# Writing the table rows of a token tower in the merged stage, in DMAs of 80 and of 7 partitions

**Profiler page.** One profiled execution on the slowest core, in us unless ns is written; L12 is line 12 of the kernel. 1 busy time (PEld: TensorE's weight loads), 2 busy tenths in 40 slices (PEclk: granted clock), 3 DMA queues, 4 the chain that ended last, 5 costly groups with the idle time before them and its releaser, 6 DMA issues. The chain is left out here.

```text
span 639.4 us, 12875 instructions
## 1 busy us (share of the span) xinstructions
PE 579.2 (91%) x4582; PEld 500.1 (78%) x4582; DVE 414.7 (65%) x816; ACT 331.6 (52%) x793; POOL 335.4 (52%) x197
## 2 busy tenths in 40 slices
PE   4999979999999999993899989999999999999980
PEld 4988645777777775663688978999999999999980
DVE  2344556777777774771367624888888888888840
ACT  4666235544445543670233316666766777766730
POOL 4566054322444350430122370788888888888744
PEclk9999979999999999995599979999999999999995
DMA  7449300000000000011100024567666776666211
GB/s 266 133 137 295 136 1 1 2 2 1 0 0 0 0 0 2 20 60 54 10 22 26 26 53 151 166 168 177 185 190 193 192 189 186 178 171 169 37 18 13
DMA packets 49906, 58.00 MB, mean 91 GB/s; under 512 B 33616, under 2 KB 42256, under 8 KB 47824
## 3 DMA queue, kind: packets, MB, share of 16 engines
q1 hardware_dynamic: 13480, 49.43, 23.0%
q0 software_dynamic: 34304, 7.99, 9.3%
q10 hardware_dynamic: 2088, 0.13, 0.4%
HBM read 50.23 MB, written 7.06 MB: 90 GB/s over the span
## 5 line engine op out<-in xcount | busy, mean ns | idle before, releaser
L1503 POOL DMA_INDIRECT y_out<-f_y,f_ids_out x48 | 113.8, 2372 | 29.0 <-issue 16.2
L910 POOL DMA_INDIRECT got<-table,ids x48 | 88.6, 1846 | 33.4 <-PE psum L1270 16.9
L344 POOL TENSOR_TENSOR b_kblk<-b_kT,s_headmask 96x1536 f32<-96x1536 f32 x15 | 41.7, 2780 | 86.7 <-ACT b_kT L517 86.7
L1316 PE MATMUL psum<-d_hi,f_hid_hi 128*87 128x192 f32 (+1 forms) x288 | 73.3, 254 | 0.0
L1316 PE MATMUL psum<-d_lo,f_hid_hi 128*87 128x192 f32 (+1 forms) x288 | 72.5, 252 | 0.0
L1316 PE MATMUL psum<-d_hi,f_hid_lo 128*87 128x192 f32 (+1 forms) x288 | 72.3, 251 | 0.0
L1290 PE MATMUL psum<-f_x_hi,gu_hi 128*128 128x260 f32 x192 | 64.4, 336 | 0.7 <-ACT f_gate L1382 0.7
L1440 DVE TENSOR_TENSOR gu_lo<-gu_raw,gu_hi 128x768 fp32r<-128x768 f32 x60 | 56.2, 957 | 6.0 <-ACT gu_hi L1346 5.4
L1346 ACT ACTIVATE gu_hi<-gu_raw 128x768 fp32r<-128x768 f32 x60 | 50.3, 838 | 17.5 <-PE psum L1316 17.5
L1461 DVE TENSOR_TENSOR f_hid<-f_gate,psum 128x260 f32<-128x260 f32 x96 | 40.6, 424 | 28.2 <-PE psum L1290 23.2
L1290 PE MATMUL psum<-f_x_lo,gu_hi 128*128 128x260 f32 x192 | 54.5, 284 | 0.0
(11 more groups left out here) (183 smaller groups left out, 1603.8 us busy)
## 6 DMA issues: line engine op xcount, KB each, us to landing
gu_raw<-expert_gu_in SPq DMA_DIRECT2D x16, 1536.0 KB, 8.6
d_raw<-expert_d_in SPq DMA_DIRECT2D x16, 576.0 KB, 6.9
a_raw<-patches_in SPq DMA_DIRECT2D x16, 512.0 KB, 4.2
y_out<-d_base SPq DMA_DIRECT2D x20, 78.0 KB
table<-rows SPq DMA_DIRECT2D x16, 87.0 KB
a_tok_w<-tok_w_in SPq DMA_DIRECT2D x1, 768.0 KB, 4.5
got<-table,ids POOLq DMA_INDIRECT x48, 7.1
y_out<-f_y,f_ids_out POOLq DMA_INDIRECT x48, 6.7
```

The source lines that it names most:

```text
L344: eng.tensor_tensor(kblk[par][:, m, :, 0:HH * PATCHES].rearrange("p b (h k) -> p b h k", h=HH), kT[:, m, :, 1:SEQ].unsqueeze(2).broadcast_ ...
L910: nc.gpsimd.indirect_dma_start(out=t["got"][p][0:n, b, :], out_offset=None, in_=table, in_offset=bass.IndirectOffsetOnAxis(ap=t["ids"][p][ ...
L1316: last = nc.tensor.matmul(down_b[b][0:n, :], xt[:, f, slots], wt[:, f, :], start=(f == 0 and i == 0), stop=(f == FET - 1 and i == 2), skip ...
L1503: nc.gpsimd.indirect_dma_start(out=out, out_offset=bass.IndirectOffsetOnAxis(ap=ids_out[p][0:n, b:b + 1], axis=0), in_=y[p][0:n, b, :], in ...
```

**Timings so far.**

| what | value |
|---|---|
| time, median of 3 runs | 641.04 us (640.23 to 642.8) |
| the profiled execution's own time | 641.25 us |
| its span in the profile | 639.4 us |
| TensorE busy | 579.2 us, 91% |
| VectorE busy | 414.7 us, 65% |
| ScalarE busy | 331.6 us, 52% |
| GpSimd busy | 335.4 us, 52% |
| DMA | 58.00 MB, mean 91 GB/s |

**Task.**

```python
h = h + attention(layernorm(h))
x = layernorm(h).reshape(n, d)                   # n = 32 * 65 = 2080, d = 192
scores = jax.nn.sigmoid(x @ gate_weight.T)       # 16 experts
topk_score, topk_ids = jax.lax.top_k(scores.T, 260)
xg = x[topk_ids]
out = silu(xg @ Wg.T) * (xg @ Wu.T) @ Wd.T       # per expert
out = out * topk_score[..., None]
y = zeros.at[topk_ids].add(out)
shared = silu(x @ Ws_g.T) * (x @ Ws_u.T) @ Ws_d.T
return h + y + shared
```

**Change tried.** The table is written in the merged stage alone, once the scores are in `rows`. SyncE issues six DMAs: for each of the three tile groups, partitions 0 to 79, and then for each the remaining 7 (6 in the last group). Each takes whole rows of 272 values for all eight chunks. The 24 DMAs of the LN2 stage and the three on ScalarE's queue are gone, and GpSimd waits for six DMAs in place of 27.

```diff
--- before.py
+++ after.py
@@ -51,6 +51,7 @@
 JT = -(-CT // TP)
 LAST = CT - (JT - 1) * TP
 LISTS = JT * CHUNKS
+EVEN = 80
 IDMID = 1040
 FIRST_AT, TURN_AT, LISTS_AT, SLOT_IDS_AT = 31, 35, (41, 44), 1
 EPS = 1e-5
@@ -719,7 +720,7 @@
             nc.gpsimd.tensor_tensor(t["d_lo0"], t["d_raw0"], t["d_hi0"].bitcast(FP32), ALU.subtract)
 
 
-def table_stage(nc, t, a, table):
+def table_stage(nc, t, a):
 
     with ExitStack() as ctx:
         def sb(name, shape, dt=FP32):
@@ -740,16 +741,6 @@
 
         def cols(x, c):
             return x[:, :, c * CT:(c + 1) * CT]
-
-        @block.sync
-        def _(sp):
-            for c in range(CHUNKS):
-                sp.wait_ge(s("row_ready"), c + 1)
-                for j in range(JT):
-                    n = TP if j < JT - 1 else LAST
-                    at = c * CT + j * TP
-                    sp.dma_start(table[at:at + n, 0:SCORE],
-                                 rows[0:n, j * CHUNKS + c, 0:SCORE]).then_inc(t["table_out"], 16)
 
         @block.tensor
         def _(pe):
@@ -948,6 +939,13 @@
 
         @block.sync
         def _(sp):
+            sp.wait_ge(s("score_rows"), 1)
+            at = table.rearrange("(g t) r -> t g r", t=CT)
+            for low, high in ((0, EVEN), (EVEN, TP)):
+                for j in range(JT):
+                    n = min(high, CT - j * TP)
+                    sp.dma_start(at[j * TP + low:j * TP + n, :, :],
+                                 rows[low:n, j * CHUNKS:(j + 1) * CHUNKS, :]).then_inc(t["table_out"], 16)
             for n in range(WIDE * WJ):
                 sp.wait_ge(s("base_ready"), n + 1)
                 sp.dma_start(out[n * TT:(n + 1) * TT, :], base[n % 2][:, :]).then_inc(t["base_out"][n % 2], 16)
@@ -1066,12 +1064,6 @@
             act.wait_ge(s("scores_turned"), 1)
             nc.scalar.activation(rows[:, :, SCORE:ROW], turn_b.rearrange("p (i e) -> p i e", e=E),
                                  ACT.Identity).then_inc(s("score_rows"), 1)
-            act.wait_ge(s("score_rows"), 1)
-            at = table.rearrange("(g t) r -> t g r", t=CT)
-            for j in range(JT):
-                n = TP if j < JT - 1 else LAST
-                nc.scalar.dma_start(at[j * TP:j * TP + n, :, SCORE:ROW],
-                                    rows[0:n, j * CHUNKS:(j + 1) * CHUNKS, SCORE:ROW]).then_inc(t["table_out"], 16)
             for c in range(WIDE + 1):
                 for u in range(WJ):
                     if c < WIDE:
@@ -1175,7 +1167,7 @@
             for c in range(WIDE):
                 for f in range(FST):
                     if c == WIDE - 1 and f == FST - 1:
-                        pool.wait_ge(t["table_out"], 16 * JT * (CHUNKS + 1))
+                        pool.wait_ge(t["table_out"], 16 * 2 * JT)
                         gather(0)
                     hidden(c, f)
             gather(1)
@@ -1567,7 +1559,7 @@
                 t["xn_" + kind] = sb(dense, "xn_" + kind, [DP, DK, TOK], FP32R)
                 t["shared_" + kind] = sb(dense, "shared_" + kind, [DP, 2, DK, FS], FP32R)
             t["rows"] = sb(dense, "rows", [TP, LISTS, ROW])
-            table_stage(nc, t, a, table)
+            table_stage(nc, t, a)
             middle_stage(nc, t, a, table, out)
         parts(ctx, 1)
         expert_stage(nc, t, a, table, out)
```

**Forecast.** The prediction took SyncE's table DMAs at the LN2 stage's end, idling TensorE, and the low clock behind them as the limit: 641.0 - 9.5 (pause) - 9.5 (clock) = 622.0 us, range 617 to 630.

**Outcome.** Run time went down by 3.6%.

| | before | after |
|---|---|---|
| median time | 640.85 us (the 3 runs above and one more) | 618.22 us (617.1 to 619.6, 4 runs) |
| ratio to before, 95% interval | | 0.9643 (0.9614 to 0.9672) |
| span of the profiled execution | 639.4 us | 616.0 us |

The kernel is 22.6 us faster. Of the page of the kernel after, here are the busy share of TensorE, its granted clock and the DMA share, in 40 slices of 15.4 us.

A forecast was written before the change was run, and what follows sets the result against it.

The forecast's parts named there:

- The pause: End of LN2 stage: without SyncE's last six table DMAs the merged stage can start about 9.5 us earlier.
- The clock: Merged stage, first limit-search rounds: full clock carries on, eight intervals take 11.2 instead of 22.3 us; 9.5 us counted.
- ScalarE's hold: Early merged stage: TensorE's 2.49 us wait for ScalarE, held 9.11 us by three DMA issues, goes; not counted again.
- The added writes: Merged stage: SyncE's 2.27 MB from about 290 us run at 310 GB/s, landing in 8 us before the first base store.
- The way to the other side: Merged stage: writes at 59 GB/s hold base stores, ScalarE and TensorE for 25 us, giving 647 us; chance of slower 0.03.

**Why the prediction was right.**

**The main cause.** SyncE's tile writes went out at 57 to 59 GB/s, with a DMA share of 0.18 to 0.19, and could not keep up with the LN2 stage. The stage's end waited 10 us for their issue while nothing computed, and the idle time took TensorE's clock from 1.00 to 0.50, where it stayed for more than 20 us of the next stage. The change ends both. From 640.9 us, moving the three score DMAs from ScalarE to SyncE alone gave 638.6 us, keeping TensorE at work through the pause besides, with filler matmuls whose results are not used, gave 627.0 us, and the whole change, without the pause, gives 618.2 us. In this order ScalarE's release is worth 2.3 us (1.1 to 3.2), the clock 11.6 us, the pause 8.8 us.

**The pause: 9.5 us were forecast.** The merged stage begins 10.4 us earlier. Of these 0.7 us are not credited to the change: ScalarE's last work of the LN2 stage ends at 287.8 us before and 287.1 us after, and over all kernels of this study it ends between 286.2 and 288.4 us. The rest, 9.7 us, agrees, as do the 8.8 us between the kernel with fillers and the changed one.

**The clock: 9.5 us were forecast, and this was the term that was too small.** The mechanism was right. The prediction gave the first eight intervals between the rounds of the limit search the mean of the later ones, 1.40 us, and took off 1.6 us for extra work in the first. Measured, the eight intervals take 11.0 us instead of 22.3, a gain of 11.3 us, where 9.5 us were put down. The first is 2.08 us long, but the others are 1.27 to 1.29 us, shorter than that mean, since no output tile is computed between them. The ninth interval was at the low clock before as well (2.32 us, 1.46 after), which adds 0.9 us. So the term is 12.1 us, and the whole gain 22.6 us instead of 19.0.

**ScalarE's hold: it was put at 2.5 us, inside the clock's term.** In the kernel before that is right (2.3 us, by the kernel with only the three score DMAs moved). But it was not seen that, had these DMAs stayed with ScalarE, the new writes would have made the hold far dearer. With the three score DMAs put back on ScalarE's queue the changed kernel took 636.3 us: beside the new writes they held ScalarE for 14.6 us, TensorE stood idle for 12.1 us and lost its clock. Two things changed there together, TensorE's speed and the length of the hold. As an estimate, a hold of the old 9.1 us would have ended 5.5 us earlier and left TensorE idle for 6.6 us; no run tried it. The gain depends on all three parts together, and their prices do not add up independently of the order.

**The added writes: 310 GB/s and 8 us were forecast.** From 288 to 298 us they ran at 214 GB/s with a DMA share of 0.80 (from 290 to 298 us alone 249 GB/s at 0.92), and of their 2.27 MB 2.24 had moved by 299.9 us, in some 11 us. The estimate of the speed was too high. It did not matter, though the first base store was issued at 299.9 us and not near 303: by then all but a rest had moved. That the split into 80 and 7 is what makes them fast was inferred from the share of 3 engines in 16. It was shown by the changed kernel with three DMAs of 87, 87 and 86 partitions, which moved the same rows at 50 to 68 GB/s and took 642.9 us, and by the tiles written in the LN2 stage in DMAs of 80 and 7, whose issues took 0.31 us instead of 1.40 us each. The Trainium skill states the rule in "DMA: Bandwidth & Descriptors", section "Why a DMA increments its semaphore by 16 and not by 1": a DMA uses the largest number of engines up to 16 that divides the slowest dimension of both its source and its destination. By that rule 87 partitions use 3 engines and 80 use 16; the shares of 0.19 and 0.80 agree with it.

**The way to the other side** was forecast as slow rows that hold the base stores for 25 us, at 647 us. The changed kernel with whole groups of 87 partitions is this case: ScalarE waited 24.9 us for a base buffer, and the time was 642.9 us, 24.7 us above the changed kernel. The price was right; the forecast is 4 us higher since it starts from 622 us and not from 618.2.

**Was the move needed?** With the split alone, the tile writes left in the LN2 stage and the scores on SyncE's queue, the kernel took 631.2 us: 2.6 us of idle time were left, and with them the low clock. With filler matmuls over this gap it took 622.9 us. So about four fifths of the gain need only the split, the scores off ScalarE and a TensorE that is kept at work. The move to the next stage gives the last 4.6 us. About 2.4 us of them are the issues that the stage's end no longer waits for; the rest shows in three of that kernel's four executions and not in the profiled one, and its cause is open.

**What to carry to other kernels.**

Where a stage ends on DMA issues of one to two microseconds each, read the DMA share of the window: a low one that stays the same while DMAs queue up, as 0.19 at 59 GB/s did here, can mean that the partition count keeps the transfers on a few engines. Here cutting 87 into 80, a multiple of 16, and 7 was a cheap cure; no other cut was tried. Price an idle gap of TensorE by the slower rounds behind it as well, for here the clock cost more (11.6 us) than the pause (8.8 us). Try such edits in combination before dropping one, because the score DMAs on ScalarE's queue, which cost 2.3 us in the kernel before, cost 18.0 us beside the new writes at the full clock.

**What the runs showed of the hardware.**

In the kernel with the split tiles in the LN2 stage, TensorE stood idle for 2.59 us at the change of stage, until 291.09 us, and the granted clock fell to 0.50, the 1.2 GHz level, at about 291.7 us, with TensorE already at work again. Gaps of 0.97 us and 0.30 us at the same place left it at 1.00. And it did not come back soon. In the kernel that only had the scores moved to SyncE's queue, TensorE was busy for all of the 12 us from 298 to 310 us at 0.50. Most of its matmuls of 96x416 took 0.55 us up to 319 us and 0.34 or 0.35 us from there on, 23 us after the stage's beginning at 296.3 us.

What TensorE did just before the clock rose is much the same in all five kernels that had lost it: six fp32 matmuls of 128x192 for a tile of the output. In the kernel before these begin at 320.45 us and the clock rises at about 321.5; with the scores alone moved it is 316.24 and 319.3 us, with the tiles split in the LN2 stage 310.45 and 312.2, with the scores back on ScalarE 314.59 and 316.5, with whole groups of 87 partitions 340.37 and 341.8. In that last kernel an earlier such tile, from 332.83 us, was not followed by a rise. So this is a coincidence in time seen five times, not a cause that any run isolated.

The issue of the same three score DMAs took very different times: 4.39 and 4.40 us on SyncE's queue when the split tile writes had been issued, 9.03 and 9.41 us on the same queue behind the slow tile writes, 9.11 us on ScalarE's queue behind them, and 14.62 us on it beside the six DMAs with the rest of the rows. So behind the slow writes it made little difference which queue issued them. That it is the transfers still under way that hold the issues fits these numbers, but no run isolated it.
